# Chain steps redistributed over the turns of a fused attention, MLP and rotation kernel

### What is the reference?

```python
ada = silu(c) @ W_ada + b_ada                  # six parts: shift, scale, gate for attention and for the MLP
h = layernorm(x) * (1 + scale_msa) + shift_msa
x = x + gate_msa * attention(h)                # qkv, softmax(q k / 3) v per head, proj
h = layernorm(x) * (1 + scale_mlp) + shift_mlp
x = x + gate_mlp * (gelu(h @ W_fc1 + b_fc1) @ W_fc2 + b_fc2)
U, _ = qr(P)                                   # P is (144, 64)
R = expm(A(silu(c) @ W.T + b))                 # skew 64 x 64, one for each batch
z = x @ U
x = x + (z @ R - z) @ U.T
```

### Which lines change?

It does five things. (1) The two q and k products of batch 1, with their evacuations on ScalarE, move from slots 0 and 1 of turn -1 to a place ahead of the first maxima, before the sixth chain step; the values of batch 1 go from slot 2 to slot 1. (2) Slots with two chain steps are those of turn 0 alone, and no longer those of turns -1 and 7. Turns -1 and 7 have eight steps fewer each, turn 0 has eight more, and the part behind the turns, which had 39 steps in 44 places, has 47 in 47: three more beside the first up projection, and the last pair's places filled. (3) GpSimd takes the inverse root of the row norms in turn 5 behind the normalisation of the next batch and the addition of a residual, not ahead of them. (4) The projection of batch 7, with its gate, comes before the first pair of the MLP, and the down projection and the up projection of the first pair change places. (5) The eight products of zeros at the very beginning, 512 columns wide, become sixteen of 256.

```diff
--- before.py
+++ after.py
@@ -42,7 +42,7 @@
     N_BASIS = 6
     CHAIN = (R - 1) + N_BASIS + R
     PAIRS = B // 2
-    FIRST_STEPS = 5
+    FIRST_STEPS = 8
     PAIR_STEPS = 13
 
     ctx = ExitStack()
@@ -227,7 +227,7 @@
         B_FIRST, B_LAST = -2, B + 1
 
         def slot_steps(t):
-            return 2 if t in (-1, B - 1) else 1
+            return 2 if t == 0 else 1
 
         def steps_before(t):
             return PROLOGUE_STEPS + NS * sum(slot_steps(u) for u in range(-1, t))
@@ -542,6 +542,11 @@
                     last = project(m[:, C * lt:C * lt + C], oTa[:, rows], oTb[:, rows], wp[:, 0, :], wp[:, 1, :])
                 filled(last, "proj", t)
 
+            def without_reader(n, m):
+
+                for _ in range(n):
+                    mm(m[:, 0:256], idle[:, 0:128], idle[:, 0:256], start=True, stop=True)
+
             def turn_a(t):
                 for n in range(NS):
                     if real(t + 1):
@@ -553,12 +558,7 @@
                         scores(t, n)
                     chain(chain_step(t, n, 0))
                     if t == -1:
-                        if n == 0:
-                            pe.wait_ge(s("wstack_ready"), 4)
-                            qk("qk2", (2,), 1, 6)
                         if n == 1:
-                            qk("qk01", (0, 1), 1, 5)
-                        if n == 2:
                             values(1, 7)
                         if n == 4:
                             shift(0, 0, 5)
@@ -607,13 +607,8 @@
                         entries(ENTRIES[t, n], 5)
                     chain(chain_step(t, n, 1))
 
-            def without_reader(n):
-
-                for _ in range(n):
-                    mm(m7[:, :], idle[:, 0:128], idle[:, :], start=True, stop=True)
-
             pe.wait_ge(s("idle_ready"), 1)
-            without_reader(8)
+            without_reader(16, m7)
             pe.wait_ge(s("ident_ready"), 2)
             pe.wait_ge(s("p_loaded"), 32)
             pe.wait_ge(s("gm_ready"), 2)
@@ -635,7 +630,11 @@
             chain(range(3, 4))
             transpose_h(1, 6)
             chain(range(4, 5))
+            pe.wait_ge(s("wstack_ready"), 4)
+            qk("qk2", (2,), 1, 6)
+            qk("qk01", (0, 1), 1, 5)
             chain(range(5, 6))
+            pe.wait_ge(s("adaT_ready"), 3)
             pe.wait_ge(s("ones_ready"), 4)
             pe.wait_ge(s("msr_ready"), 1)
             for t in range(-1, B):
@@ -707,31 +706,38 @@
             pe.wait_ge(s("wfc_ready"), 6)
             pe.wait_ge(s("max_done"), NS * B)
             up_projection(0, 0)
+            chain(mlp_step(0))
             weighted(B - 1, G - 1, 7)
-            chain(mlp_step(0))
+            chain(mlp_step(1))
             up_projection(0, 1)
             by_token(B - 1, 0, 6)
-            chain(mlp_step(1))
+            chain(mlp_step(2))
             pe.wait_ge(s("exp_done"), NS * B)
             up_projection(0, 2)
             by_token(B - 1, 1, 5)
-            chain(mlp_step(2))
+            chain(mlp_step(3))
             up_projection(0, 3)
-            chain(mlp_step(3))
+            chain(mlp_step(4))
             channels(B - 1, 6)
             up_projection(0, 4)
-            chain(mlp_step(4))
+            chain(mlp_step(5))
             transpose_h(B + 3, 5)
+            chain(mlp_step(6))
+            projection(B - 1, 6)
+            chain(mlp_step(7))
             for u in range(PAIRS - 1):
                 at = FIRST_STEPS + PAIR_STEPS * u
-                up_projection(u + 1, 0)
-                chain(mlp_step(at))
-                if u == 0:
-                    projection(B - 1, 5)
+                if u:
+                    up_projection(u + 1, 0)
+                    chain(mlp_step(at))
+                    x2_channels(2 * u - 1)
+                    chain(mlp_step(at + 1))
+                    down_projection(2 * u, 0)
                 else:
-                    x2_channels(2 * u - 1)
-                chain(mlp_step(at + 1))
-                down_projection(2 * u, 0)
+                    down_projection(2 * u, 0)
+                    chain(mlp_step(at))
+                    up_projection(u + 1, 0)
+                    chain(mlp_step(at + 1))
                 chain(mlp_step(at + 2))
                 up_projection(u + 1, 1)
                 chain(mlp_step(at + 3))
@@ -1106,19 +1112,19 @@
                     drained(nc.vector.tensor_tensor(xb, m[:, 0:n * C].rearrange("p (b c) -> p b c", b=n), xb, ALU.add), f"w{lt}", key)
 
             gated("proj", B - 2, 0, res[:, :, :])
-            chain(mlp_step(0))
+            for i in range(3):
+                chain(mlp_step(i))
             by_token(B - 1, 0)
-            chain(mlp_step(1))
+            chain(mlp_step(3))
             by_token(B - 1, 1)
-            chain(mlp_step(2))
+            chain(mlp_step(4))
             mlp_statistics(B - 2)
-            chain(mlp_step(3))
-            chain(mlp_step(4))
+            for i in range(5, FIRST_STEPS):
+                chain(mlp_step(i))
+            gated("proj", B - 1, 0, res[:, :, :])
             for u in range(PAIRS - 1):
                 at = FIRST_STEPS + PAIR_STEPS * u
                 chain(mlp_step(at))
-                if u == 0:
-                    gated("proj", B - 1, 0, res[:, :, :])
                 for i in range(1, 5):
                     chain(mlp_step(at + i))
                 gated("fc2", 2 * u, 1, res2[:, :, :])
@@ -1250,11 +1256,7 @@
                     if real(t):
                         exp(t, n)
                     if t == -1:
-                        if n == 0:
-                            evac_qk("qk2", 1, 2, 1)
                         if n == 1:
-                            evac_qk("qk01", 1, 0, 2)
-                        if n == 2:
                             evac_values(1)
                         if n == 4:
                             shift(0, 0)
@@ -1292,6 +1294,8 @@
             stack_rows(act, 0, 5, 0)
             evac_values(0)
             evac_hT(1)
+            evac_qk("qk2", 1, 2, 1)
+            evac_qk("qk01", 1, 0, 2)
             for t in range(-1, B):
                 turn_a(t)
 
@@ -1611,13 +1615,13 @@
             for t in range(-1, B):
                 if t > 0:
                     shift(t, 1)
-                if t == BASIS_TURN:
-                    basis_norms()
                 if t >= 0:
                     normalise(t + 3)
                     last_parts(t + 3)
                 if real(t - 2):
                     added("proj", t - 2, res[:, :, :], "x1_ready")
+                if t == BASIS_TURN:
+                    basis_norms()
                 if t >= 0 and real(t + 1):
                     shift(t + 1, 0)
                 if real(t - 2):
```

### What did one profiled run look like?

The page is one execution under the profiler, slowest core; times in us unless marked ns, Lnnn a source line. Parts: engine busy times, 40 slices in busy tenths (PEclk is TensorE's granted clock), DMA queues, the critical chain, the costliest instruction groups (busy, mean ns, idle before and its releaser), DMA issues.

```text
span 340.9 us, 7271 instructions
## 1 busy us (share of the span) xinstructions
PE 289.4 (85%) x2614; PEld 174.2 (51%) x2614; DVE 228.4 (67%) x716; ACT 136.0 (40%) x239; POOL 122.5 (36%) x314
## 2 busy tenths in 40 slices
PE   7996867998897799898968887798798879989795
PEld 4353533544354466465634644454545555656673
DVE  4577677787679879899774799845455634565434
ACT  5112121576565546666444445533243222241311
POOL 7625434388035235282444212402046353000000
PEclk9555555699999989999995979955599967999999
DMA  7666251534724204124141000000000000000004
GB/s 211 198 146 147 59 118 31 132 112 95 203 52 91 51 21 94 50 63 99 26 96 42 3 3 1 3 3 0 2 0 1 3 1 0 0 2 1 2 0 140
DMA packets 18437, 19.60 MB, mean 57 GB/s; under 512 B 2971, under 2 KB 14941, under 8 KB 18401
## 3 DMA queue, kind: packets, MB, share of 16 engines
q1 hardware_dynamic: 17769, 18.16, 21.1%
q10 hardware_dynamic: 632, 0.97, 1.0%
HBM read 14.06 MB, written 4.88 MB: 56 GB/s over the span
## 4 chain that ended last, share of the span: by engine, by line
PE 49%; DVE 31%; issue 8%; POOL 5%; DMA 3%; ACT 2%; SPq 1%; DVEq 0%; POOLq 0%; ACTq 0%
DVE nm L992 11%; PE m L680 7%; PE pst L294 5%; PE m L511 5%; PE m L316 4%; PE pst L404 4%; PE m L300 3%; DVE gm L796 3%; DVE gp L795 3%; PE pst L295 3%; PE pst L659 2%; PE ps L659 2%; DVE qst L831 2%; PE m L294 2%; DMA qks<-nmT 2%
## 5 line engine op out<-in xcount | busy, mean ns | idle before, releaser
L1222 ACT ACTIVATE pex<-pst 128x1024 f32<-128x1024 f32 x64 | 65.5, 1024 | 61.7 <-PE pst L492 61.0
L992 DVE TENSOR_REDUCE nm<-ps 128x4 f32<-128x1024 f32 x64 | 78.1, 1220 | 16.4 <-PE ps L472 14.1
L511 PE MATMUL m<-pex,ve 128*32 128x256 f32 x512 | 39.1, 429 | 0.0
L825 DVE TENSOR_SCALAR pm<-m 64x1 f32<-64x1 f32 x64 | 13.6, 212 | 36.7 <-PE m L316 36.4
L472 PE MATMUL ps<-qks 54*128 54x256 bf16 x256 | 28.3, 303 | 8.1 <-DVE nm L992 8.0
L300 PE MATMUL m<-gm,ident 64*64 64x65 f32 x126 | 24.4, 282 | 9.7 <-DVE gm L796 8.7
L316 PE MATMUL m<-qst,ident 64*64 64x64 f32 (+42 forms) x128 | 21.2, 247 | 12.1 <-DVE qst L831 11.7
L316 PEld LDWEIGHTS m<-qst,ident 64*64 64x64 f32 x128 | 13.7, 150 | 34.1 <-DVE qst L831 26.0
L300 PEld LDWEIGHTS m<-gm,ident 64*64 64x64 f32 x126 | 14.3, 159 | 31.3 <-DVE gm L796 22.6
L492 PE MATMUL pst<-qks 56*128 56x256 bf16 x256 | 27.4, 294 | 1.0 <-DMA qks<-nmT 1.0
L1551 POOL TENSOR_TENSOR xin<-xin,res 128x288 f32<-128x288 f32 x15 | 11.9, 793 | 42.9 <-DVE res L1021 42.9
(11 more groups left out here) (246 smaller groups left out, 549.0 us busy)
## 6 DMA issues: line engine op xcount, KB each, us to landing
qks<-scr_qk SPq DMA_DIRECT2D x62, 72.0 KB
scr_qk<-parts SPq DMA_DIRECT2D x24, 144.0 KB, 2.0
qks<-scr_qk SPq DMA_DIRECT2D x58, 36.0 KB
wrT_a<-in_w_rot_dram SPq DMA_DIRECT2D x8, 256.0 KB
gates<-scr_ada SPq DMA_DIRECT2D x2, 576.0 KB, 6.6
out_dram<-xin SPq DMA_DIRECT2D x8, 144.0 KB, 2.0
xin<-in_x_dram SPq DMA_DIRECT2D x1, 864.0 KB, 10.6
qks<-nmT SPq DMA_DIRECT2D x28, 4.0 KB
```

The lines of the kernel that those rows point to most:

```text
L511: last = mm(m[32 * j:32 * j + 32, 0:L], columns[:, 32 * (4 * g + j) - 16 * second:][:, 0:32], pex[:, n % 4, 2 * e + i, :], start=(n % 4 == ...
L992: nc.vector.tensor_reduce(nm[:, lt, :, 2 * g:2 * g + 2], ps2[:, :, :].rearrange("p e (h l) -> p e h l", h=2), AX.X, ALU.max, negate=True). ...
L1222: nc.scalar.activation(pex[:, n % 4, :, :], pst[0][:, :, :], ACT.Exp, scale=ATT_SCALE).then_inc(s("exp_done"), 1)
```

### What were the times without the change?

| | |
|---|---|
| median of three runs | 343.67 us |
| profiled execution, and its span | 342.72 us, 340.9 us |
| TensorE (PE) busy | 289.4 us, 85% |
| VectorE (DVE) busy | 228.4 us, 67% |
| ScalarE (ACT) busy | 136.0 us, 40% |
| GpSimd (POOL) busy | 122.5 us, 36% |
| mean granted TensorE clock | 0.838 |
| chain that ended last | PE 49%, DVE 31%, issue 8%, POOL 5%, DMA 3% |
| first row maximum of batch 0, of batch 1 | 31.0 us, 59.5 us |
| first exponential of the last turn, its last one | 216.0 us, 243.2 us |

### What was predicted before the run?

A serial chain of 133 TensorE-VectorE steps, costing by slot, was taken to set the time. Terms -4 + 8 - 4.5 - 9 + 4 gave about -6, from 343.7 to 338 us, range 330 to 346.

### Faster or slower?

Run time went down by 3.0%.

Four runs took 334.95, 331.95, 330.63 and 333.08 us, median 332.51, against 343.46 us (four runs, 342.35 to 347.9): a ratio of 0.9696, 95% interval 0.9611 to 0.978. The profiled execution is the slowest of the four: 334.95 us, with a span of 333.2 us, 7.7 us shorter than the span before.

A forecast was written before the change was run, and what follows sets the result against it.

The forecast's parts named there:

- turn -1: Turn -1: single steps shorten slots from 3.35 to 2.0 us; less about 3 us first-maximum delay, 4 us net gained.
- turn 0: Turn 0: second steps beside its score and value products lengthen it from 19.1 to 27 us, 8 us lost.
- turn 5: Turn 5: GpSimd's 3.9 us stall for row norms and TensorE's 2.3 us wait both go, 4.5 us gained.
- the last turn: Last turn, 32 us at clock 0.57: without second steps 11 us gained if the clock stays up, else 3; 9 taken.
- the MLP: MLP behind the turns: eight more steps, 0.3 us of product each and some waits, 4 us lost.
- the better case: Last turn: the clock stays up without the second steps, and 11 us are gained.
- The adverse case: Turn 0 takes two round trips a slot at low clock, 33 us; last turn gains only 4; kernel about 348 us.
- The zero products at the beginning: Kernel start: the zero products keep their total width, so they change nothing.

### Why the time fell, and why the prediction was right about it

The kernel went from 343.5 to 332.5 us, inside the forecast 330 to 346 and in the forecast direction; the likeliest value, 338, was 5.5 us too high. The chances were 0.42 for faster by over 2%, 0.46 for within 2%; so the outcome was the second likeliest of three. The forecast was a sum of five terms: turn -1 4 us gained, turn 0 8 lost, turn 5 4.5 gained, the last turn 9 gained, the MLP 4 lost.

**The total was right in part by luck.** In the profiles the last turn gained 7.7 us more than forecast, turn -1 2.8 more and turn 5 1.9 more; turns 0 and 1 lost 8.4 us more, the MLP 1.0 and turn 6 0.9. Errors of about 12 and about 10 us cancelled to 2. That the medians fell by 11.0 us and the profiled spans by only 7.7 is because the profiled execution after, 334.95 us, is the slowest of its four and that before, 342.72 us, lies under its median.

**Main cause: the last turn no longer carries two chain steps a slot.** Before, the turn from its first exponential to the first GELU took 36.1 us at a granted clock of 0.62; after, 19.4 us at 1.00. With this part alone put into the kernel before (eight steps moved behind the turns, and the order there) it took 331.0 instead of 342.7 us (ratio 0.9692, interval 0.9617 to 0.9767). With the second steps put back into the last turn of the changed kernel, that turn took 35.7 us again and the kernel 338.6 us. The waits of the last turn, before:

```profile
PE m L316 <- DVE qst L831: 5.8, 8, 1.2
...
ACT pex L1222 <- PE pst L492: 15.1, 8, 3.4
```

and after:

```profile
ACT pex L1228 <- PE pst L492: 4.6, 6, 1.8
```

(engine and line that waited, what for, total us, times, longest; the releaser of L316 is VectorE's chain step.) Before, TensorE (PE m L316) stood idle 5.8 us for VectorE's chain results, in eight waits of at most 1.2 us; after, that wait is no longer among the longest, and ScalarE's exponentials wait 4.6 us for their scores instead of 15.1. TensorE is busy 18.7 of 19.4 us.

How much of the 16.7 us is the clock? Before, the turn was 30.2 us of products and 5.9 us of waits; after, 18.7 and 0.6. With the waits of the old last turn filled by 64 products of zeros the clock stayed at 1.00, and the turn ended in 31.0 us with all 16 steps still in it; 9.7 us of that were the zeros, so the products that are needed took 19.5 us, or up to 21.4 where their records overlap those of the zeros. By these rows, of the 16.7 us some 9 to 11 are products that run faster at full clock, 5.2 are waits, and 1 to 3 are the products of the eight steps. This split is an estimate from one profile, in which the ends of the products are modelled, but the times of single products agree: one of the 80 that apply the attention weights (L511) took 535 ns in the mean before, 385 ns with the zeros and 385 ns after. The clock falls because of the waits, as the zeros show, so both large parts come from the second step of a slot.

By the Trainium skill, "TensorE: Matmul & The Clock Gate", section "What's actually happening", the clock is set by how busy TensorE has recently been. The last turn agrees: TensorE was busy 84% of it at a clock of 0.62, 94% of it at 1.00 with the zeros, and 97% of it at 1.00 after the change. But the mean of a stage does not give its clock: after the change TensorE was busy 98% of turn 1 at 0.72, and 83% of turn 2 at 1.00.

**Where this term failed.** The prediction took this turn for 32 us and for 17 us of products at full clock, and then gave 9 us, between 11 for a clock that stays up and 3 for one that stays down. It was 16.7 us. The 17 us were nearly right (18.7 measured), and the clock did stay up. Three things made the term too small: the window ended at 247.5 us, while the turn's effect reached to the first GELU at 252.1; the better case kept 32 - 11 = 21 us, so 4 us of waits beside the 17, where 0.6 us were left; and the chance of a low clock took 2 us more off. Only the term of turn 0, taken with turn 1 behind it, was missed by as much (8.4 us against 7.7).

**The steps that went behind the turns** were put at 4 us lost. The part behind the first GELU took 93.8 us instead of 88.8, both at a clock of 0.93: 5 us. Right.

**Row norms later in GpSimd's turn** were put at 4.5 us gained. Turn 5 went from 26.1 to 19.7 us, its clock from 0.87 to 1.00. With this move alone the kernel took 337.4 us, 5.3 less by the medians, 2 to 7 by the interval of the ratio. GpSimd had waited 3.9 us for the norms with TensorE's next transpose behind it; now the norms are nearly there when it comes (0.57 us of wait). Right, 1.9 us low by the profile of the turn.

**Turn -1 with single steps, q and k ahead** was put at 4 us gained. Measured 8.2 less 1.4 for the later first maximum, 6.8. With the second steps put back into turn -1 of the changed kernel that turn took 27.6 us instead of 20.3, so 7.3 of the 8.2 us are the steps. The slot times of 3.35 and 2.0 us held. The first maximum came 1.4 us later in the profile, not 3. The early q and k lengthened the way from the chain step ahead of them to the first score product from 3.8 to 6.1 us, though their products take over 3 us, because they partly fill a stretch where TensorE had stood idle 1.6 us for VectorE's chain step. With q and k back in the slots the first maximum still came at 32.2 us, behind a prologue that ran 1.5 us later in that profile, so its time alone does not show what they cost.

**Turn 0 with double steps** was put at 8 us lost. It was 11.0, and turn 1 took 5.4 us more in the profiled execution, which the prediction did not have at all. Before, the clock came up at about 66 us, in turn 0, and stayed up through turn 1; after, it goes back to half at about 68 us, comes up at about 77 us, falls again at 81 us and is full only from about 98 us on. Ahead of that last fall TensorE waited 1.6 us for the second chain step of the last slot of turn 0, a wait that the same place had not before. Turn 1's own code hardly changed; TensorE is busy all the time there and yet at half clock. The row of the wait, and three microseconds of turn 1:

```profile
80.97 0.47 PE L300 MATMUL m<-gm,ident 64*64 64x65 f32 x2 [1.61 <-DVE gm L802]
...
87.00:90.00 3.00, 3.00 (x21) 0.93 (x14) 1.07 (x1) 1.29 (x2) 0.00 (x0) 0.50 0.92 282
```

So turn 1 inherits the clock of the stage ahead. That is not the same in each run: in the changed kernel with second steps in the last turn too, whose code is the same up to there, the wait of 1.6 us came too, and turn 1 took 22.3 us at 0.94. The price of moving the steps from turn -1 to turn 0 is shown as a whole by the changed kernel with its double slots back in turn -1: 326.4 instead of 332.5 us, ratio to the kernel before 0.9504 against 0.9696. The intervals (0.9394 to 0.9613 and 0.9611 to 0.978) overlap by a hair, but the stages say the same: turns 0 and 1 took 43.8 us instead of 57.5, for 7.3 us more in turn -1.

**The adverse case** that the prediction named, turn 0 falling into the pattern of the last turn at the low clock with 33 us, came true in its pattern: 29.7 us at a clock of 0.62. Turn 0 and turn 1 together lost 16.4 us, more than the 14 that this case gave turn 0 alone. The kernel did not end slower because the other half of the case, that the last turn would gain only 4 us, did not come true.

**The zero products at the beginning**, now sixteen of 256 columns, were put at nothing, and no run changes them alone. With the second steps left in turn -1 all parts together gave 342.7 - 326.4 = 16.3 us; the norms (5.3) and the relieved last turn (11.7), each put alone into the kernel before, make 17.0 of it. So nothing is seen of early q and k and of the zero products. But each of these gains is uncertain by 2 us or more, so some microseconds either way would not show: what the two are worth stays open.

So of the change, two parts gave about 17 us, and one, the chain steps moved from turn -1 to turn 0, took about 6 back. Open is also what the early q and k are worth with single steps: with them back in slots 0 and 1 the kernel took 336.7 us, 4 us more, but the intervals overlap, and only 0.8 us of it can be seen at the start of turn 0 (53.5 against 52.7 us).

### What carries over to other kernels?

A serial chain woven into a dense stream is cheap where TensorE has enough other work between two steps, and dear where it has not. Here eight steps cost 16.7 us in the last turn and 5.0 us among the products of the MLP. Count the steps a slot carries and look at the granted clock of that stage: in this kernel a stage with many waits of up to 1.2 us cost the waits, and then the lower clock for everything in it, and in turn 1 for the stage behind. Put double steps where TensorE is at the low clock and has little to do anyway (7.3 us in turn -1 here), not where they hold up a stage that could run at full clock (13.7 us in turns 0 and 1); and when a waiting instruction stands in front of independent work in an in-order queue, as the norms did, move it behind.

### What did the runs show that was not expected?

*More work made a stage shorter.* Sixteen groups of four products of zeros in the last turn of the kernel before, 256 columns each, took that turn from 36.1 to 31.0 us: they cost 9.7 us of TensorE's time, but the products that are needed became 9 to 11 us shorter and the waits of the chain's products 4.1 us (5.8 to 1.7).

*Being ready sooner was of no use to the store behind it.* q and k of batch 1 were ready about 6 us sooner (the store of their first part is issued at 32.3 us instead of 38.4), but in the changed kernel the first loads that need it were issued at 42.60 us, against 43.01 before. SyncE's queue, after:

```profile
32.30 1.14 SPq L1378 DMA_DIRECT2D scr_qk<-parts  x1
34.84 2.02 SPq L1381 DMA_DIRECT2D scr_qk<-parts  x2
42.60 0.64 SPq L266 DMA_DIRECT2D qks<-scr_qk  x2
```

The first store of 144 KB took 10.3 us to land, where the median is 2.0; before the change it was issued at 38.4 us and took 4.5. So it landed at 42.6 and 42.9 us, almost the same moment, though issued 6 us apart. The rotation weights' loads of 256 KB each, the last four issued from 22.6 us on in the same queue, lie ahead of it; that they are the reason is argued from the order and from that common moment, not shown by a run. At the end of turn -1, which is now shorter, TensorE then stands idle 2.7 us for these stacks, a wait the kernel before did not have:

```profile
52.02 0.61 PE L472 MATMUL ps<-qks 54*128 54x256 bf16 x4 [2.73 <-DMA qks<-scr_qk]
```
